# Attention normalizer in four strips of the array, its reciprocal spread by DMA

## What was changed

The K sums become 64 columns, four for each block of 128 rows. Eight matmuls of 32 columns write the sums of all 16 heads into one PSUM bank, one strip of 32 partitions for each, in one pass after the first logits. ScalarE takes 1/n of that bank once. The result goes to DRAM, and eight loads bring it back with each row repeated over 64 partitions. VectorE's four scalings move behind the masks of the first four pairs. The output weights of the tree are loaded in two halves, the second after the first spread.

```diff
+        def spread_n(g):
+            Y.wait_ge(a_rn, g + 1)
+            Y.dma_start(out=nrm_d, in_=s_nrm).then_inc(d_nrm, 16)
+            Y.wait_ge(d_nrm, 16 * (g + 1))
+            if g == 0:
+
+                Y.wait_ge(v_bd, 2)
+            for pr in range(4):
+                for a in range(2):
+                    row = 64 * (pr % 2) + 2 * (pr // 2) + a
+                    Y.dma_start(
+                        out=s_rn[pr][64 * a:64 * a + 64, :].rearrange("p (h j) -> p h j", h=2),
+                        in_=bass.AP(tensor=nrm_d.tensor, offset=nrm_d.offset + 512 * row,
+                                    ap=[[0, 64], [32 * 512, 2], [1, 512]])).then_inc(d_rn[pr], 16)
+
         for t in range(NT - 1):
+            if t % 4 == 0:
+                spread_n(t // 4)
...
-        load_w(s_wout, wout_d, d_wout, 16)
+        load_w(s_wout[:, 0:8192], wout_d[0:1024, :], d_wout[0], 8)
...
+        G.wait_ge(d_rn[3], 32)
+        load_w(s_wout[:, 8192:16384], wout_d[1024:2048, :], d_wout[1], 8)
...
-        def recip_n(g, pr):
-            rn, k = s_rn[pr % 2], 4 * g + pr
-            S.wait_ge(t_n, k + 1)
-            if k >= 2:
-                S.wait_ge(v_qn, k - 1)
-            S.activation(rn, pp[3], AF.Ln, bias=s_cns[:, 1:2]).then_inc(a_nl, 1)
-            S.wait_ge(a_nl, k + 1)
-            S.activation(rn, rn, AF.Exp, scale=-1.0).then_inc(a_rn, 1)
+        def recip_n(g):
+            S.wait_ge(t_n, g + 1)
+            S.activation(s_nrm, bank(6), AF.Ln, bias=s_cns[:, 1:2]).then_inc(a_nl, 1)
+            S.wait_ge(a_nl, g + 1)
+            S.activation(s_nrm, s_nrm, AF.Exp, scale=-1.0).then_inc(a_rn, 1)
...
-            V.tensor_copy(kb3[0:64, :, 0:64], kvs3[0:64, :, 64:65].broadcast_to([64, 8, 64]))
-            V.tensor_copy(kb3[64:128, :, 64:128],
-                          kvs3[64:128, :, 64:65].broadcast_to([64, 8, 64])).then_inc(v_kb, 1)
+            for a in range(2):
+                p = slice(64 * a, 64 * a + 64)
+                V.tensor_copy(kb3[p, 0:4, a:a + 1], kvs3[p, 0:4, 64:65])
+                i = V.tensor_copy(kb3[p, 4:8, 2 + a:3 + a], kvs3[p, 4:8, 64:65])
+            i.then_inc(v_kb, 1)
...
-            scale_phi(g, 0)
             phi_q(g, 2)
-            scale_phi(g, 1)
             phi_q(g, 3)
-            scale_phi(g, 2)
             dec(g)
-            scale_phi(g, 3)
...
             for p in range(1, 4):
+                scale_phi(g, p - 1)
                 for c in (2 * p, 2 * p + 1):
                     right(g, c)
                 for c in (2 * p, 2 * p + 1):
                     left(g, c)
                 mask(g, p)
+            scale_phi(g, 3)
...
-            for h in range(2):
-                j = 2 * pr + h
-                T.wait_ge(v_phi, 8 * g + j + 1)
-                i = T.matmul(pp[3][:, 512 * h:512 * (h + 1)], s_kb[b][:, 128 * j:128 * (j + 1)],
-                             s_phi[:, 512 * j:512 * (j + 1)], start=True, stop=True)
+            T.wait_ge(v_phi, 8 * g + 8)
+            for j in range(8):
+                q = j % 4
+                i = T.matmul(pp[3][32 * q:32 * q + 32, 0:512], s_kb[b][:, 4 * j:4 * j + 32],
+                             s_phi[:, 512 * j:512 * (j + 1)], start=(j < 4), stop=(j >= 4),
+                             tile_position=(0, 32 * q))
             i.then_inc(t_n, 1)
...
-            norm(g, 0)
             q_pair(g, 2)
-            norm(g, 1)
             q_pair(g, 3)
-            norm(g, 2)
             if g == 0:
                 T.wait_ge(d_win, 16)
             logits(g, 0)
-            norm(g, 3)
+            norm(g)
```

More of the change, by code:

```diff
@@ L103, in build_nc @@
     bcol_d = din("bcol", [128, 24])
+    nrm_d = nc.dram_tensor("nrm", [128, 512], F32, kind="Internal").ap()
     path_np, thr_np = _path_tables()
@@ L123, in build_nc @@
     s_path = sb("s_path", 256, BF16)
-    s_kb = [sb(f"s_kb{b}", 1024, BF16) for b in range(NB)]
+    s_kb = [sb(f"s_kb{b}", 64, BF16) for b in range(NB)]
+    s_rn3 = sb("s_rn3", 1024, F32)
     s_bv = sb("s_bv", 512, F32)
@@ L156, in build_nc @@
     s_bd = [s_phi[:, 3072:4096], s_xn[0]]
-    s_tmp = [s_kb[1].bitcast(F32), s_msk[:, 5120:6144].bitcast(F32)]
-    s_dec = s_msk[:, 6144:6656]
+    s_tmp = [s_rn3[:, 0:512], s_msk[:, 5120:6144].bitcast(F32)]
+    s_dec = s_msk[:, 1536:2048]
     s_sil = [s_xn[1], s_bv.bitcast(BF16)]
-    s_rn = [s_msk[:, 2048:4096].bitcast(F32), s_msk[:, 4096:6144].bitcast(F32)]
+    s_nrm = s_msk[:, 2048:3072].bitcast(F32)
+    s_rn = [s_msk[:, 2048 * (i + 1):2048 * (i + 2)].bitcast(F32) for i in range(3)] + [s_rn3]
     pp = [nc.alloc_psum_tensor(f"p{i}", [128, 1024], F32).ap() for i in range(4)]
@@ L210, in build_nc @@
     d_wv = [sem(f"d_wv{c}") for c in range(8)]
-    d_wo, d_wq, d_win, d_wout = sem("d_wo"), sem("d_wq"), sem("d_win"), sem("d_wout")
+    d_wo, d_wq, d_win = sem("d_wo"), sem("d_wq"), sem("d_win")
+    d_wout = [sem(f"d_wout{i}") for i in range(2)]
+    d_nrm = sem("d_nrm")
+    d_rn = [sem(f"d_rn{pr}") for pr in range(4)]
     v_cns, v_st, v_mv, v_xn = sem("v_cns"), sem("v_st"), sem("v_mv"), sem("v_xn")
@@ L445, in prog_act @@
                 save_kv(1)
[L446 to L452, removed]
+            for pr in range(1, 4):
+                exp_q(g, pr)
+            recip_n(g)
             S.preload_act_table_set(SET_SILU)
@@ L517, in build_kb @@
         def build_kb(b):
-            kb3 = s_kb[b].rearrange("p (j f) -> p j f", j=8)
+            kb3 = s_kb[b].rearrange("p (j f) -> p j f", f=4)
             V.wait_ge(a_kvs, b + 1)
             V.wait_ge(g_zero, b + 1)
-            V.tensor_copy(kb3[0:64, :, 0:64], kvs3[0:64, :, 64:65].broadcast_to([64, 8, 64]))
-            V.tensor_copy(kb3[64:128, :, 64:128],
-                          kvs3[64:128, :, 64:65].broadcast_to([64, 8, 64])).then_inc(v_kb, 1)
+            for a in range(2):
[3 more added lines that the diff above has]
+            i.then_inc(v_kb, 1)
         def build_bd(b):
@@ L584, in scale_phi @@
         def scale_phi(g, pr):
-            rn, ph = s_rn[pr % 2], s_phi[:, 1024 * pr:1024 * (pr + 1)]
-            V.wait_ge(a_rn, 4 * g + pr + 1)
+            rn, ph = s_rn[pr], s_phi[:, 1024 * pr:1024 * (pr + 1)]
+            V.wait_ge(d_rn[pr], 32 * (g + 1))
             V.scalar_tensor_tensor(ph, rn, 1.0 / EPS_AT, ph, ALU.min,
@@ L606, in right @@
                 V.wait_ge(v_on, 2 * g + 1)
+                V.wait_ge(t_c, 2 * g + 2)
             elif c % 2 == 0:
                 V.wait_ge(v_lf, 7 * g + c // 2)
+                V.wait_ge(v_qn, 4 * g + c // 2)
             V.scalar_tensor_tensor(chunk_of(2 * c + 1), pp[slot][:, 512 * (c % 2):512 * (c % 2 + 1)],
@@ L646, in prog_vec @@
                 V.tensor_copy(s_bd[1], bank_b(2 * slot)).then_inc(v_bdt, 1)
-            scale_phi(g, 0)
             phi_q(g, 2)
-            scale_phi(g, 1)
             phi_q(g, 3)
-            scale_phi(g, 2)
             dec(g)
-            scale_phi(g, 3)
             if g == 0:
                 build_kb(1)
-                V.wait_ge(v_qn, 4)
                 build_bd(1)
-                V.wait_ge(v_bd, 2)
-            V.wait_ge(v_qn, 4 * g + 4)
             top(g, 1)
@@ L824, in q_pair, with norm @@
                 i.then_inc(t_q, 1)
[L826 to L830, removed]
+        def norm(g):
+            b = g // NG
+            if g > 0:
                 T.wait_ge(v_on, 2 * g)
@@ L833, in norm @@
                 T.wait_ge(a_kvs, 2)
-            if pr == 0 and g % NG == 0:
+            if g % NG == 0:
                 T.wait_ge(v_kb, b + 1)
-            for h in range(2):
-                j = 2 * pr + h
-                T.wait_ge(v_phi, 8 * g + j + 1)
-                i = T.matmul(pp[3][:, 512 * h:512 * (h + 1)], s_kb[b][:, 128 * j:128 * (j + 1)],
-                             s_phi[:, 512 * j:512 * (j + 1)], start=True, stop=True)
+            T.wait_ge(v_phi, 8 * g + 8)
[4 more added lines that the diff above has]
+                             tile_position=(0, 32 * q))
             i.then_inc(t_n, 1)
@@ L854, in counts @@
         def counts(g):
-            T.wait_ge(a_nl, 4 * g + 4)
+            T.wait_ge(a_nl, g + 1)
             T.wait_ge(v_dec, g + 1)
@@ L876, in out_ffn @@
             for n in range(16):
+                if g == 0 and i_ == 0 and n == 8:
+                    T.wait_ge(d_wout[1], 16)
                 if i_ == 0 and n % 2 == 0:
@@ L924, in prog_pe @@
                     if g == 0 and i_ == 0:
-                        T.wait_ge(d_wout, 16)
+                        T.wait_ge(d_wout[0], 16)
                     out_ffn(g, i_, slot, (0, 1)).then_inc(t_o, 1)
```

## What the kernel has to compute

```python
xn = _layernorm(x)                       # x: 16 x 2048 x 1024
q, k = feature_map(q), feature_map(k)    # x > 0: x + 1, else exp(x); 16 heads of 64
kv = einsum('bhnd,bhnm->bhdm', k, v)
qkv = einsum('bhnd,bhdm->bhnm', q, kv)
k_sum = k.sum(axis=2)
normalizer = maximum(einsum('bhnd,bhd->bhn', q, k_sum), 1e-6)[..., None]
attn = (qkv / normalizer) @ Wo.T + bo
# feed-forward: 8 trees of 255 nodes; logits = xn @ W_in.T + b_in; each token walks
# down 7 levels by the sign of the logits; silu(logits) of the nodes it met @ W_out.T
y = x + attn + ffn
```

## Baseline

| what | value |
|---|---|
| time, median of 3 runs | 963.88 us (963.5 to 964.36) |
| profiled execution, its own time | 963.63 us |
| its span, slowest core | 962.6 us (all cores 960.2 to 962.6) |
| granted TensorE clock, all cores | 1.0 |
| TensorE busy | 935.5 us, 97% |
| VectorE, ScalarE busy | 415.9 us (43%), 327.7 us (34%) |
| share of TensorE in the chain that ended last | 95%; the sums of n (L839) 1% |
| one scaling of phi(q) (L587) on VectorE | 1225 ns, x32 |
| idle time ahead of the logits (L848) | 1.4 us in all, until VectorE's L609 |
| DMA | 75.14 MB, 78 GB/s on average |

### Profiler output for the unedited kernel

How to read it: one execution, slowest core, us unless ns; L and a number is a source line. 1 busy time by engine, 2 the same in 40 slices (tenths; PEclk the granted TensorE clock), 3 DMA queues, 4 the chain that set the end, 5 groups by cost and what they waited for, 6 DMA issues and landing times.

```text
span 962.6 us, 13089 instructions; the slowest of 8 cores (960.2 to 962.6 us)
## 1 busy us (share of the span) xinstructions
PE 935.5 (97%) x4864; PEld 428.7 (45%) x4864; DVE 415.9 (43%) x617; ACT 327.7 (34%) x450; POOL 17.2 (2%) x29
## 2 busy tenths in 40 slices
PE   2999999999999999999999999999999999999998
PEld 1444444444444444444444444444444444444443
DVE  4545556755557116414711651371146117314711
ACT  2254443344355107303610640274045107304500
POOL 3010000000010000000000000000000000000000
DMA  9859934444355121022012102710220130022011
GB/s 192 173 109 203 203 102 111 118 97 103 99 85 92 44 89 42 1 88 88 1 44 88 44 1 88 147 28 1 110 66 1 44 110 22 1 88 88 1 45 65
DMA packets 40333, 75.14 MB, mean 78 GB/s; under 512 B 19280, under 2 KB 19408, under 8 KB 40272
## 3 DMA queue, kind: packets, MB, share of 16 engines
q1 hardware_dynamic: 31312, 54.35, 18.4%
q0 software_dynamic: 8528, 18.88, 12.3%
q10 hardware_dynamic: 432, 1.08, 0.4%
HBM read 72.20 MB, written 16.78 MB: 92 GB/s over the span
## 4 chain that ended last, share of the span: by engine, by line
PE 95%; DMA 2%; DVE 1%; ACT 1%; issue 1%; ACTq 0%; DVEq 0%
PE p L880 23%; PE p L705 22%; PE p L848 22%; PE p L820 11%; PE p L869 11%; DMA s_wq<-x 2%; PE p L839 1%; PE p L723 1%; PE p L737 1%; PE p L695 1%; PE p L858 0%; DVE s_st L486 0%; ACT s_xnt L348 0%; DVE s_st L487 0%; DVE s_msk L609 0%
## 5 line engine op out<-in xcount | busy, mean ns | idle before, releaser
L705 PE MATMUL p<-s_kvw,s_xnt 128*128 128x512 bf16 x1024 | 230.1, 382 | 4.4 <-ACT s_xnt L348 4.4
L848 PE MATMUL p<-s_xnt,s_win 128*128 128x512 bf16 x1024 | 225.9, 379 | 1.4 <-DVE s_msk L609 1.4
L880 PE MATMUL p<-s_kvw,s_msk 128*128 128x512 bf16 x1024 | 226.4, 379 | 0.0
L638 DVE TENSOR_TENSOR s_x<-p,s_x 128x1024 f32<-128x1024 f32 x31 | 38.0, 1224 | 281.7 <-PE p L880 281.7
L848 PEld LDWEIGHTS p<-s_xnt,s_win 128*128 128x128 bf16 x1024 | 100.1, 98 | 122.5 <-issue 2.2
L880 PEld LDWEIGHTS p<-s_kvw,s_msk 128*128 128x128 bf16 x1024 | 100.2, 98 | 120.8
L705 PEld LDWEIGHTS p<-s_kvw,s_xnt 128*128 128x128 bf16 x1024 | 99.2, 98 | 121.4 <-issue 8.2
L413 ACT ACTIVATE s_phi<-p,s_bcol 128x512 bf16<-128x512 f32 x64 | 43.7, 683 | 320.9 <-PE p L820 320.9
L869 PE MATMUL p<-s_wo,s_phi 128*128 128x512 bf16 x512 | 115.9, 379 | 0.0
L820 PE MATMUL p<-s_xnt,s_wq 128*128 128x512 bf16 x512 | 114.6, 379 | 0.0
L869 PEld LDWEIGHTS p<-s_wo,s_phi 128*128 128x128 bf16 x512 | 50.1, 98 | 60.4
(11 more groups left out here) (83 smaller groups left out, 428.9 us busy)
## 6 DMA issues: line engine op xcount, KB each, us to landing
s_x<-x SPq DMA_DIRECT2D x60, 512.0 KB, 3.7
y<-s_x SPq DMA_DIRECT2D x31, 512.0 KB, 2.6
s_wo<-wot POOLq DMA_DIRECT2D x2, 2048.0 KB, 21.1
s_win<-wint POOLq DMA_DIRECT2D x1, 4096.0 KB, 65.3
s_kvw<-woutt POOLq DMA_DIRECT2D x1, 4096.0 KB, 29.6
s_kvw<-wkt POOLq DMA_DIRECT2D x8, 256.0 KB, 19.1
s_kvw<-wvt POOLq DMA_DIRECT2D x8, 256.0 KB, 28.6
s_wq<-wqt POOLq DMA_DIRECT2D x1, 2048.0 KB, 36.7
```

Of the source, the lines that this page charges most:

```text
L638: V.tensor_tensor(s_x[buf_x(s)], pp[slot], s_x[buf_x(s)], ALU.add).then_inc(v_y, 1)
L705: i = T.matmul(pp[slot][:, 512 * half:512 * (half + 1)], s_xnt[g][:, 512 * c + 128 * q:512 * c + 128 * (q + 1)], s_w[:, 1024 * c + 512 * h ...
L848: i = T.matmul(pp[slot][:, 512 * ab:512 * (ab + 1)], s_win[:, 2048 * c + c0:2048 * c + c0 + 128], s_xnt[g][:, 512 * c:512 * (c + 1)], star ...
L880: i = T.matmul(pp[slot][:, 512 * half:512 * (half + 1)], s_msk[:, 512 * n + 128 * i_:512 * n + 128 * (i_ + 1)], s_wout[:, 1024 * n + 512 * ...
```

## Expected

TensorE, busy 97% of the span, was taken to bound the kernel. From 963.9 us, 8 us for the shorter pass and 1.4 us for a wait came off and 3 us of delays were added: 957.5 us, range 954 to 963.

## Measured

The kernel now needs 2.9% more time.

The changed kernel takes 991.3 us (median of 4 runs) against 963.85 us. The ratio is 1.0289, with a 95% interval from 1.0216 to 1.0361. It is slower, where faster was forecast.

The account below looks back on a forecast made before the run.

Parts of the forecast that it names:

- the shorter pass: Sums of n on TensorE: 1.76 us per group becomes 0.6 to 0.9 us, about 1.0 us saved per group, 8 us in all.
- Wrong step 1: 1/n through DRAM: store 2.0 us, first two loads about 3.7 us, first factors some 7.5 us after the sums.
- Wrong step 2: Four 1.2 us scalings between VectorE's tree-walk rounds: round about 3.95 us against 3.46 us of logits; 0.2 us per usual group.
- Wrong step 3: Loads 2.5 us later stall VectorE, then logits: 16 to 18 us lost against 8 saved, about 972 us; slower 0.14.
- The second half of the output weights: Its late load in the first group was charged up to 1 us.
- The 1.4 us wait of the first group: TensorE's wait in the first group should go, since ScalarE reaches its silu earlier: 1.4 us saved.

## Afterwards

### Why the prediction was wrong

**The main cause.** Each group now multiplies by 1/n factors that come back from DRAM, and they come too late. With the store and the loads left out the kernel took 963.4 us. With both kept from the third group on, the loads just as slow to land, but nobody waiting for them (the scalings waited for the store alone), it took 963.04 us. With the waits it took 991.3 us. So the wait for the loads costs about 28 us; in the six groups that had the traffic, the traffic and the store cost nothing that shows. On the slowest core, in a usual group, the chain of waits runs through the store (2.11 us), the issue of the first load (0.58 us) and its landing (6.02 us). VectorE stands 2.83 us at its first scaling, the PSUM slot of the fifth logits comes free later, and TensorE stands 2.51 us.

**Right: the shorter pass.** The forecast put the pass in four strips at 0.6 to 0.9 us. It took 0.55 us, and with the 0.09 us ahead of it 0.64 us, against 1.74 us for the four separate pairs before (0.43 to 0.44 us each). The Trainium skill (TensorE: Matmul & The Clock Gate, section Measured speedup vs the span model) gives 2.38 times for three column tiles of 32 at 512 columns. The trace here, with four tiles in two rounds, shows 1.74 / 0.64 = 2.7 times; with one tile more that fits, though no run here has three.

**Wrong step 1: when the first factor lands.** The forecast took 3.7 us for the first two loads, from a 512 KB load of x, and so had them land 7.5 us after the sums, "just when VectorE has masked the first pair". On the slowest core, core 6, the factor was there 10.4 us after the sums. Issue to use took 6.8 us there (471.76 to 478.52) and 5.1 us on core 0 (470.42 to 475.49). The loads of x that gave the 3.7 us come one at a time; here eight loads are under way together. On core 6 nothing moved for 2.2 us after the first issue. In the next 4.4 us, at 150 GB/s, the DMA moved some 660 KB where the first two loads hold 524 KB, so later loads had a share of that rate. By this estimate the share is worth under 1 us; what sets the 2.2 us and the rate stays open. The Trainium skill (DMA: Bandwidth & Descriptors, section Rules for kernel authors) says that two transfers to separate halves of the partitions share the same 16 engines and gain nothing by being two. The busy share of 0.97 at 236 GB/s behind the first factor fits that; no run here loads all 128 partitions at once. Part of the lateness is the source: with each partition reading rows of x of its own the kernel took 981.7 us (x is another tensor too, so the shared rows are not shown to be the reason). Part is bytes: with bf16 factors it took 980.4 us. Neither alone brings it back.

**Wrong step 2: the scalings within the walk.** The forecast charged 0.2 us for a usual group for moving the four scalings between the rounds of the tree walk. With store and loads left out, the stretch from the counts (the two matmuls with which the walk starts) to the first output matmul still took 22.2 us against 21.15 us: 1.05 us. The forecast round of 3.95 us came out at 4.11 and 4.46 us, the longer one with a mask that waits for the `left` ahead of it. That cancels the gain of the shorter pass, so even with factors in time the kernel stands at 963.4 us, not at 957.5 us. Putting the four scalings ahead of the walk instead gave 963.32 us. This points to the single late pass: it leaves no scaling for the time before the walk, where three of four had begun before the last sums. No run makes the sums earlier, so that much is argued and not shown.

**Wrong step 3: the size of the other side.** The way to a slower kernel was named as it happened (loads 2.5 us late, VectorE in order, logits short of PSUM), but given too small a chance, and about 972 us. It left out the clock. After its wait of 2.51 us on core 6 TensorE's granted clock was 0.63 for the stretch from 482 to 486 us, and 64 logits matmuls took 15.76 us in place of 13.82 us. On core 0, whose waits in that group were 0.74, 0.49 and 0.85 us, the clock stayed at 1.00.

**The account of the slowest core.** This is for the profiled execution, the longest of the four. Measured start to start, the eight stretches from the counts to the first output matmul took 220.6 us against 175.7 us before, so +44.9 us. Without store and loads they took 183.2 us, so 7.5 us of that is the scalings within the walk and 37.4 us the late factors. Of the 37.4 us, 24.0 us is TensorE's waits for `right` (31.9 us in all against 7.9 us without the loads). The other 13.4 us is matmuls that take longer: the granted clock of the eight stretches is 0.88 to 0.95, against 1.00 without the loads. The pass saves 8 x 1.06 = 8.5 us (from the first q to the first logits behind the counts 21.81 us in place of 22.87 us). The first group began 1.45 us sooner (269.87 against 271.32 us). The sum, 44.9 - 8.5 - 1.45 = 35.0 us, lies beside a span longer by 35.3 us (962.6 to 997.9).

**Held to the rest.** The second half of the output weights was charged up to 1 us; TensorE waited 0.29 us for it. The 1.4 us wait of the first group did not go to zero: in its place stands one of 3.94 us behind the late first factor. Without store and loads, waits of 0.24 and 0.49 us were left of it.

### What to carry to other kernels

Work taken out of the bound engine pays only if the result it produces still reaches its next user in time. Before moving a product through DRAM, add up the whole way (store, issue, landing with all loads under way together, not one load alone) and set it against the moment at which the first consumer is free. An engine that works in a fixed order stops entirely at the first late operand. Count also what a long wait of the bound engine may cost behind it: here, on the slowest core, more than a third of what the late factors cost went with a lower clock. If the lead of the engine in fixed order over the bound engine is a few microseconds per stage, work added between its rounds spends that lead even when every operand is in time.

### What was not expected of the hardware

- Of eight queued loads of 256 KB, the first six took 5.22 us to issue on core 6 and 3.83 us on core 0 (0.87 and 0.64 us each), against 0.33 us for a single load of x.
- Loads of 256 KB in which 64 partitions read the same two rows of 2 KB landed in 5.6 us on some cores and 8.1 us on others, and which core was the slowest changed from run to run (core 6 in two, cores 0 and 3 in the others). With rows of x of their own all cores had 5.2 to 5.7 us. With half the bytes two of the eight profiled cores stayed late. What sets those cores apart is open.
- In the changed kernel every TensorE wait of 3.8 us or more within the groups was followed by a lower granted clock (0.50 to 0.74 over the 5 us behind it, so 1.2 GHz for part or all of them), and none below 2 us was. In between it went either way: a wait of 2.09 us on core 7 was followed by 0.66, one of 3.75 us on core 5 by 1.00. Why is open.
